# A macaron transformer block on one core: quantise phase rebuilt per matrix, feed-forward rows normalised further ahead

### Which function is being tuned?

```python
def _layernorm(x, axis=-1, eps=1e-05):
    m = jnp.mean(x, axis=axis, keepdims=True)
    v = jnp.var(x, axis=axis, keepdims=True)
    return (x - m) / jnp.sqrt(v + eps)

def absmean_quant(w):
    scale = jnp.mean(jnp.abs(w))
    mask = (jnp.abs(w) >= scale * 0.7).astype(w.dtype)
    return jnp.sign(w) * mask

def _L0_ffn_ref(x, w1, b1, w2, b2):            # w1 1024 x 256, w2 256 x 1024
    h = jnp.einsum('bsd,fd->bsf', x, absmean_quant(w1)) + b1
    h = jax.nn.gelu(h, approximate=False)
    return jnp.einsum('bsf,df->bsd', h, absmean_quant(w2)) + b2

x = x + 0.5 * _L0_ffn_ref(_layernorm(x), ...)  # changed
x = x + _L0_attn_ref(_layernorm(x), ...)       # 16 heads, causal
x = x + 0.5 * _L0_ffn_ref(_layernorm(x), ...)  # changed
x = x + 0.5 * _L1_ffn_ref(_layernorm(x), ...)  # 8 experts, top 2
x = x + _L1_attn_ref(_layernorm(x), ...)       # retention
x = x + 0.5 * _L1_ffn_ref(_layernorm(x), ...)
```

### Which lines change?

The weights, their absolute values and the quantised results are handled one matrix at a time, each with its own load semaphore and sum; ternary values come from the stored absolute values and a sign of plus or minus a half, and ScalarE copies w1's transposes out. The constants in the attention buffers are set by a DMA and by VectorE instead of GpSimd. The first group is normalised, split, transposed and copied within the quantise phase. In both feed-forward phases the bias is added by two bf16 matmuls per group into the accumulating banks, ScalarE makes the high part of the rows, the low part is made by GpSimd (first feed-forward) or VectorE (second), the two parts have a PSUM bank each, and each piece of work on the next group comes a step or more sooner. VectorE makes the rest of a GELU chunk before those pieces.

```diff
+ROW_BANK = 6
+
+
+def turn_rows(pe, m, yp, part):
+
+    bank = m.ps[:, ROW_BANK + part, :].bitcast(F16)
+    for k in range(KD):
+        for i in range(GT):
+            j = k * GT + i
+            last = pe.transpose(bank[:, j * P:(j + 1) * P], yp[:, part, i, k * P:(k + 1) * P], m.ident16[:])
+    return last
+
+
+def copy_rows(nc, m, yT, slot, part):
+
+    return nc.vector.tensor_copy(yT[:, slot, part].rearrange("p k t -> p (k t)"), m.ps[:, ROW_BANK + part, :].bitcast(F16))
+
+
+def row_buffers(sb):
+
+    return (sb("ffn_y", [P, GT, D], F32), sb("ffn_y_parts", [P, 2, GT, D], F16),
+            sb("ffn_yT", [P, 2, 2, KD, GT * P], F16))
+
+
...
-            sp.dma_start(m.ident[:], a["c_ident"]).then_inc(loaded.sem, 16)
-            sp.dma_start(w1n[:], a["L0_ffn_w1"].rearrange("(c p) d -> p c d", p=P)).then_inc(loaded.sem, 16)
-            sp.dma_start(w2n[:], a["L0_ffn_w2"].rearrange("(c p) f -> p c f", p=P)).then_inc(loaded.sem, 16)
-            sp.dma_start(m.b1T[:], a["L0_ffn_b1"].rearrange("(c p) -> p c", p=P), allow_slow_non_contiguous=True).then_inc(loaded.sem, 16)
-            sp.dma_start(m.b2h[:], a["L0_ffn_b2"].rearrange("(a d) -> a d", a=1).broadcast_to([P, D])).then_inc(loaded.sem, 16)
+            sp.dma_start(m.ident[:], a["c_ident"]).then_inc(loaded1.sem, 16)
+            sp.dma_start(w1n, a["L0_ffn_w1"].rearrange("(c p) d -> p c d", p=P)).then_inc(loaded1.sem, 16)
+            sp.dma_start(w2n, a["L0_ffn_w2"].rearrange("(c p) f -> p c f", p=P)).then_inc(loaded2.sem, 16)
+            sp.dma_start(m.b1T[:], a["L0_ffn_b1"].rearrange("(c p) -> p c", p=P), allow_slow_non_contiguous=True).then_inc(filled.sem, 16)
+            sp.dma_start(m.b2n[:], a["L0_ffn_b2"].rearrange("(a d) -> a d", a=1).broadcast_to([BIAS_ROWS, D])).then_inc(filled.sem, 16)
             sp.wait_ge(xs.sem, 16)
             sp.dma_start(m.x[:, GT:, :], h[:, GT:, :]).then_inc(xs.sem, 16)
+            sp.wait_ge(ones_set.sem, 1)
+            ones = m.onesb[0:PARTS, None, :].broadcast_to([PARTS, STEP_BUFFERS * HG * S // P, P])
+            sp.dma_start(m.over.Kp[QK:QK + PARTS].rearrange("q r h (n t) -> q (r h n) t", t=P), ones).then_inc(set_rows.sem, 16)
...
-            nc.gpsimd.memset(m.over.Kp[QK:QK + PARTS], 1.0).then_inc(cleared.sem, 1)
-            pool.wait_ge(cleared.sem, 1)
-            nc.gpsimd.memset(m.over.V[:, :, :, HD:HP], 0.0).then_inc(cleared.sem, 1)
-            pool.wait_ge(cleared.sem, 2)
-            nc.gpsimd.memset(m.over.V[:, :, :, HD:HD + 1], 1.0).then_inc(cleared.sem, 1)
+            link = linker(pool, pchain)
             pool.wait_ge(var.sem, 1)
-            refine_root(nc, linker(pool, pchain), m.var[:, 0:GT], m.rstd[:, 0:GT], m.nt[:, 0:GT]).then_inc(rstd.sem, 1)
+            refine_root(nc, link, m.var[:, 0:GT], m.rstd[:, 0:GT], m.nt[:, 0:GT]).then_inc(rstd.sem, 1)
+            pool.wait_ge(yhigh.sem, 1)
+            nc.gpsimd.tensor_tensor(yp[:, 1], y[:], yp[:, 0], ALU.subtract).then_inc(ylow.sem, 1)
 
         @block.scalar
         def _(act):
-            act.wait_ge(loaded.sem, loaded.at(80))
-            nc.scalar.activation(absw[:], w1n[:].rearrange("p c d -> p (c d)"), ACT.Abs,
-                                 accum_out=rows[:, 0:1]).then_inc(summed.sem, 1)
-            act.wait_ge(summed.sem, summed.at(1))
-            nc.scalar.activation(absw[:], w2n[:].rearrange("p c d -> p (c d)"), ACT.Abs,
-                                 accum_out=rows[:, 1:2]).then_inc(summed.sem, 1)
+            for n, (w, ready) in enumerate(((w1n, loaded1.at(32)), (w2n, loaded2.at(16)))):
+                act.wait_ge((loaded1, loaded2)[n].sem, ready)
+                w_ = w.rearrange("p c d -> p (c d)") if n == 0 else w.rearrange("p c f -> p (c f)")
+                nc.scalar.activation(absw[:, n], w_, ACT.Abs, accum_out=rows[:, n:n + 1]).then_inc(summed.sem, 1)
+            act.wait_ge(normed.sem, 1)
+            nc.scalar.copy(yp[:, 0], y[:]).then_inc(yhigh.sem, 1)
+            for n in range(2):
+                act.wait_ge(tdone.sem, tdone.at(n + 1))
+                nc.scalar.mul(m.w1qT[:, n, :], ps[:, 1 + n, :].bitcast(F16), 2.0).then_inc(copied1.sem, 1)
 
         @block.tensor
         def _(pe):
 
-            pe.wait_ge(summed.sem, summed.at(2))
-            pe.wait_ge(chain.sem, chain.at(1))
-            pe.matmul(ps[:, 0, 0:2], m.ones[:], rows[:], start=True, stop=True).then_inc(total.sem, 1)
-
-            for n in range(4):
-                pe.wait_ge(quant.sem, quant.at(n // 2 + 1))
-                if n >= 2:
-                    pe.wait_ge(tcopied.sem, tcopied.at(n - 1))
-                bank = ps[:, 1 + n % 2, :].bitcast(F16)
+            for n in range(2):
+                pe.wait_ge(summed.sem, summed.at(n + 1))
+                pe.wait_ge(chain.sem, chain.at(1))
+                pe.matmul(ps[:, 5 * n, 0:1], m.ones[:], rows[:, n:n + 1], start=True, stop=True).then_inc(total.sem, 1)
+
+            def turn_weights(n):
+                bank = ps[:, 1 + n, :].bitcast(F16)
                 for j in range(8):
                     if n < 2:
                         src = q1[:, j, n * P:(n + 1) * P]
@@ -248,51 +284,67 @@
                     last = pe.transpose(bank[:, j * P:(j + 1) * P], src, m.ident16[:])
                 last.then_inc(tdone.sem, 1)
 
+            pe.wait_ge(quant.sem, quant.at(1))
+            turn_weights(0)
+            turn_weights(1)
+            for part, ready in enumerate((yhigh, ylow)):
+                pe.wait_ge(ready.sem, 1)
+                turn_rows(pe, m, yp, part).then_inc(yturned.sem, 1)
+            pe.wait_ge(quant.sem, quant.at(2))
+            turn_weights(2)
+            turn_weights(3)
+
         @block.vector
         def _(dve):
             link = linker(dve, chain)
 
             link(nc.vector.memset(m.ones[:], 1.0))
+            nc.vector.memset(m.onesb[:], 1.0).then_inc(ones_set.sem, 1)
+            link(nc.vector.memset(m.over.V[:, :, :, HD:HP], 0.0))
+            link(nc.vector.memset(m.over.V[:, :, :, HD:HD + 1], 1.0))
 
             dve.wait_ge(xs.sem, 16)
-            stats, aggregate, _ = layer_norm_steps(nc, dve, m, link, m.x[:, 0:GT, :], None, GT, YS)
+            stats, aggregate, apply = layer_norm_steps(nc, dve, m, link, m.x[:, 0:GT, :], y, GT, YS)
             stats()
             aggregate().then_inc(var.sem, 1)
-            dve.wait_ge(loaded.sem, loaded.at(80))
+            dve.wait_ge(loaded1.sem, loaded1.at(32))
             link(nc.vector.tensor_copy(m.ident16[:], m.ident[:]))
-            link(nc.vector.tensor_scalar(m.b2h[:], m.b2h[:], 0.5, None, ALU.mult))
-            dve.wait_ge(total.sem, total.at(1))
-            link(nc.vector.tensor_scalar(thr[:, 0:2], ps[:, 0, 0:2], 1.0 / (F0 * D), 0.7, ALU.mult, ALU.mult))
-            link(nc.vector.tensor_scalar(thr[:, 2:4], thr[:, 0:2], -1.0, None, ALU.mult))
-
-            for n, (w, q) in enumerate(((w1n, q1), (w2n, q2))):
-                w_, q_ = w[:].rearrange("p c d -> p (c d)"), q[:].rearrange("p c d -> p (c d)")
-                link(nc.vector.tensor_scalar(below[:], w_, thr[:, 2 + n:3 + n], None, ALU.is_le))
-                ins = nc.vector.scalar_tensor_tensor(out=q_, in0=w_, scalar=thr[:, n:n + 1], in1=below[:],
-                                                     op0=ALU.is_ge, op1=ALU.subtract)
-                if n == 1:
-                    link(ins)
-                    ins = nc.vector.tensor_scalar(q_, q_, 0.5, None, ALU.mult)
-                ins.then_inc(quant.sem, 1)
-                dve.wait_ge(quant.sem, quant.at(n + 1))
-            for n in range(4):
-                dve.wait_ge(tdone.sem, tdone.at(n + 1))
-                bank = ps[:, 1 + n % 2, :].bitcast(F16)
-                if n < 2:
-                    ins = nc.vector.tensor_copy(m.w1qT[:, n, :], bank)
-                else:
-                    ins = nc.vector.tensor_copy(m.w2qT[:, :, (n - 2) * P:(n - 1) * P],
-                                                bank.rearrange("p (f q) -> p f q", f=NF))
-                ins.then_inc(tcopied.sem, 1)
+
+            def signs(w, q):
+                link(nc.vector.tensor_scalar(q, w, 0.0, 0.5, ALU.is_ge, ALU.subtract))
+
+            def ternary(n, q):
+                dve.wait_ge(total.sem, total.at(n + 1))
+                t = thr[:, n:n + 1]
+                link(nc.vector.tensor_scalar(t, ps[:, 5 * n, 0:1], 1.0 / (F0 * D), 0.7, ALU.mult, ALU.mult))
+                link(nc.vector.tensor_scalar(t, t, 1e-37, None, ALU.max))
+                nc.vector.scalar_tensor_tensor(out=q, in0=absw[:, n], scalar=t, in1=q, op0=ALU.is_ge,
+                                               op1=ALU.mult).then_inc(quant.sem, 1)
+            q1_, q2_ = q1[:].rearrange("p c d -> p (c d)"), q2[:].rearrange("p c f -> p (c f)")
+            signs(w1n.rearrange("p c d -> p (c d)"), q1_)
+            dve.wait_ge(rstd.sem, 1)
+            apply().then_inc(normed.sem, 1)
+            ternary(0, q1_)
+            dve.wait_ge(loaded2.sem, loaded2.at(16))
```

(196 more changed lines are left out.)

32 lines of the change are left out of this document (21 added, 11 removed).

### What does the profiler show before the change?

The page is one execution under the profiler, slowest core; times in us unless marked ns, Lnnn a source line. Parts: engine busy times, 40 slices in busy tenths (PEclk is TensorE's granted clock), DMA queues, the critical chain, the costliest instruction groups (busy, mean ns, idle before and its releaser), DMA issues. The chain is left out here.

```text
span 1564.3 us, 32717 instructions
## 1 busy us (share of the span) xinstructions
PE 1196.2 (76%) x11892; PEld 833.9 (53%) x11892; DVE 1159.5 (74%) x2338; ACT 670.8 (43%) x1532; POOL 567.5 (36%) x759
## 2 busy tenths in 40 slices
PE   2785659999998766537999993888888337999991
PEld 1453424444443533326999991444444137989990
DVE  7656766777772478776888884899898576788884
ACT  1452115666667366524665661111111025655560
POOL 6313410000000166323555532565666513444430
PEclk9998888999999888857999996999999758999996
DMA  4001850343300143312111113111100012111115
GB/s 149 1 1 40 129 114 2 56 59 51 43 2 1 55 138 122 123 55 65 45 44 47 47 34 118 35 34 35 34 28 21 3 55 69 44 45 42 47 34 172
DMA packets 63555, 87.58 MB, mean 56 GB/s; under 512 B 10658, under 2 KB 43490, under 8 KB 63330
## 3 DMA queue, kind: packets, MB, share of 16 engines
q1 hardware_dynamic: 53794, 63.77, 16.2%
q0 software_dynamic: 7488, 20.46, 4.1%
q10 hardware_dynamic: 2176, 2.10, 0.4%
HBM read 63.29 MB, written 22.81 MB: 55 GB/s over the span
## 5 line engine op out<-in xcount | busy, mean ns | idle before, releaser
L1436 ACT ACTIVATE ex_gelu<-ps,ex_biases 128x128 f32<-128x128 f32 x624 | 177.9, 368 | 190.1 <-PE ps L1392 189.3
L841 DVE TENSOR_REDUCE at_max_pieces<-ps 128x1 f32<-128x512 f32 (+3 forms) x384 | 189.9, 550 | 65.0 <-PE ps L689 49.4
L1392 PE MATMUL ps<-ex_gelu_parts,ex_weights 128*128 128x128 f16 x3744 | 221.8, 219 | 0.2 <-DVE ex_gelu_parts L1476 0.2
L823 ACT ACTIVATE expert_weights<-ps 128x512 f32<-128x512 f32 (+3 forms) x384 | 173.1, 491 | 113.6 <-PE ps L702 75.0
L1392 PEld LDWEIGHTS ps<-ex_gelu_parts,ex_weights 128*128 128x128 f16 x3744 | 212.3, 98 | 0.6 <-DVE ex_gelu_parts L1476 0.5
L1472 DVE COPY ex_weights<-expert_weights 128x2048 f16 (+1 forms) x234 | 199.2, 879 | 1.1 <-issue 1.1
L1370 POOL DMA_INDIRECT moe_out<-ex_out,slot_outputs x78 | 94.1, 1207 | 232.7 <-DVE ex_out L1509 232.7
L1364 POOL DMA_INDIRECT ex_rows<-moe_rows,slot_tokens x78 | 124.2, 1593 | 87.7 <-POOLq L1057 60.0
L150 POOL TENSOR_TENSOR newton<-rstd 128x4 f32<-128x4 f32 x36 | 10.9, 303 | 384.9 <-DVE rstd L144 382.9
L686 PE MATMUL ps<-expert_weights 96*128 96x512 bf16 (+3 forms) x384 | 117.7, 336 | 23.8 <-DVE at_max_pieces L841 16.5
L1392 PE MATMUL ps<-ex_yT,ex_weights 128*128 128x128 f16 x1872 | 120.4, 222 | 15.5 <-DVE ex_yT L1482 14.4
(11 more groups left out here) (249 smaller groups left out, 2205.5 us busy)
## 6 DMA issues: line engine op xcount, KB each, us to landing
ew_raw<-in_L_ffn_W SPq DMA_DIRECT2D x32, 512.0 KB, 3.8
expert_weights<-qk_parts SPq DMA_DIRECT2D x96, 128.0 KB, 6.6
qk_parts<-pr_parts SPq DMA_DIRECT2D x16, 384.0 KB, 2.5
moe_rows<-rt_rows SPq DMA_DIRECT2D x8, 512.0 KB, 3.0
re_expert_rows<-moe_out SPq DMA_DIRECT2D x16, 256.0 KB, 2.7
re_rotation<-in_c_rotation SPq DMA_DIRECT2D x16, 256.0 KB, 2.5
co_rows<-moe_out SPq DMA_DIRECT2D x16, 256.0 KB, 4.6
w_natural<-in_L_ffn_w SPq DMA_DIRECT2D x2, 1024.0 KB, 7.5
```

The source lines that it names most:

```text
L823: nc.scalar.activation(E[:, (s * NU + u) % 2, hh, j * P:GW], ps[:, SB + n % NSB, j * P:GW], ACT.Exp, scale=HD ** -0.5).then_inc(ex.sem, 1)
L841: nc.vector.tensor_reduce(mx[:, s % 2, hh * BT + i, bk:bk + 1], ps[:, max_bank(c), 0:width(pieces[n])], AX.X, ALU.max).then_inc(mxd.sem, 1)
L1392: last = pe.matmul(bank[:, mo * P:(mo + 1) * P], w[:, pw, k, mo * P:(mo + 1) * P], act[:, pa, k, :], start=(k == 0 and n == 0), stop=(k == ...
L1436: last = nc.scalar.activation(g32[:, n, c, :], bank[:, c * P:(c + 1) * P], ACT.Gelu, bias=bb[:, par, n, c:c + 1], scale=scale)
```

### What were the times without the change?

| | us |
|---|---|
| median of 3 runs | 1565.47 (1563.86 to 1565.86) |
| the profiled execution's own time | 1566.1 |
| its span | 1564.3 |
| TensorE busy | 1196.2 (76%) |
| VectorE busy | 1159.5 (74%) |
| quantise phase and first rows: start to first up projection | 36.74 |
| first feed-forward: first up projection to start of the last sum into x | 36.74 to 117.53 |
| second feed-forward: first normalising to start of the last sum into x | 536.34 to 655.41 |
| steady step of the first feed-forward, GELU start to GELU start | 65.10 to 66.83 |
| rest of one GELU chunk on VectorE (L529), median | 0.691 |
| fp16 cast of a group's rows on VectorE (L480), shortest and longest | 0.694 and 2.853 |
| fp16 rest of a group's rows on VectorE (L484), shortest and longest | 1.218 and 3.249 |

### What was predicted before the run?

The prediction took the kernel, where the change acts, to be a chain, not a busy engine; 12 + 14 + 20 + 1 = 47 us less gave 1518 us, range 1505 to 1534.

### What happened to the run time?

New time over old: 0.9692, so faster.

The changed kernel took 1517.77 us in the median of 4 runs (1515.77 to 1518.15), the kernel before 1565.66 us on the same chip (1563.86 to 1566.84): a ratio of 0.9692, 95% interval 0.9676 to 0.9709. The forecast was 1518. The profiled execution took 1515.77 us.

What follows compares the result with a forecast made beforehand.

Steps and rivals of the forecast that it cites:

- The quantise phase: Up to the first up projection: separate load semaphores and first rows handled beside move its start from 36.74 to near 24.5, 12 us less.
- The first feed-forward: Its groups take 21.8 us against 13.9 for eight steady steps; 3 times 4.8, about 14 us less.
- The step that failed: First feed-forward: the new order leaves transposes (1.2), bias matmuls (0.4) and perhaps 1.5 us waiting per group.
- the 7.9 us a group above the steady steps: First feed-forward, three times over: TensorE's waits for split and copied rows, with VectorE's cast stretched from 0.69 to 2.85 us.
- The second feed-forward: Groups fall from 27.5 to about 21 us, 3 times 6.5 or about 20 us less.
- 1 at its start: Start of the second feed-forward: 1 us less because the first split no longer runs beside the bias sum.
- A group takes 27.5 us: Second feed-forward before the change: the group length read from the profile, with eight steps of 2.18 us being 17.4.
- The bound by ScalarE: Second feed-forward: ScalarE bounds the eight steps of 2.18 us, 17.4 a group, and gains a copy of about 1.05 us.
- Nothing later is touched: After the changed phases: the prediction counted no gain or loss there.
- The way to a slower kernel: Group-end waits stay as GpSimd's low part holds VectorE's rests, and quantising gains nothing: some 8 us more, near 1573; chance 0.02.

### Why the forecast held, and which of its steps did not

**The cause.** The largest single part of the gain is the output bias leaving GpSimd. Moved alone into the kernel before, as two bf16 matmuls per group, it brought 1567.32 us to 1540.37 (ratio 0.9842, 0.9821 to 0.9863); in the traces it is 22.8 of the 46.2 us that the changed stretches gave. The sum of 2.86 us ran beside VectorE's cast of the same rows, which took 2.85 us there and 0.69 us without it. The rest of the GELU chunk (what is left over when the chunk is rounded to fp16) stood behind that cast on VectorE, and ScalarE and TensorE stood behind the rest. TensorE's stand between turning the two fp16 parts of the next rows, for the copy out of their one PSUM bank, fell with it from 2.53 to 0.96 us. In the second feed-forward GpSimd makes those rests itself, and the sum took 3.4 us a group of its time. The Trainium skill, page "SBUF — State Buffer", section "Who interferes with whom", says that VectorE in a 2-port mode and GpSimd exclude each other for a whole instruction; the trace agrees, as the cast ended 0.56 us after the sum did. The share depends on what else is changed: put back into the changed kernel, where the cast is on ScalarE, the sum cost 12.2 us (1530.22 us, ratio 0.9772), 3.2 of them in the first feed-forward. How much the cast moved alone would have given beside the old sum was not measured.

**The quantise phase**, forecast 12 us: the first up projection moved from 36.74 to 25.73 us, 11.0 less. The forecast named separate loads and the first rows handled alongside, and did not weigh them. With only those rows put back at the head of the feed-forward, the first up projection started at 27.44, so they are 1.7 us of it. In that kernel the rows began at 20.58 us, against 28.80 before, so 8.2 us come from the weights being done sooner; the other 1.1 is the row work itself, where before the fp16 rest of the rows took 3.25 us beside the bias sum and then 1.23. The 8.2 us were not taken apart by runs. The traces show that the absolute values start 3.5 us sooner (8.20 against 11.73), and that VectorE's first pass over weights starts at 8.70, before any mean is known, and not at 16.91, behind the means of both matrices. VectorE's last copy was forecast to end near 23 us and ended at 25.41. 1.9 us of that are VectorE's sign pass over w2, which took 3.15 us beside GpSimd's making of the second fp16 part of the rows, and 1.22 us in the kernel without those rows in the phase: a stretch like that of the cast.

**The first feed-forward**, forecast 14 us, measured 11.9. The group length was misread: the two GELUs at 57.68 and 79.45 us are the eighth of their groups, not the first. By the first ones (38.66, 59.89, 81.19, 102.17) the groups took 21.2, 21.3 and 21.0 us, not 21.8. After, they take 17.0, 17.1 and 17.1, as forecast. The term is 12.3 for the three groups, less the 0.4 us that the bias matmuls cost the last one.

**The step that failed** is the one that laid the gain of this feed-forward on the new order, each piece of work on the next rows a step or more sooner. The forecast took the 7.9 us a group above the steady steps as TensorE's waits for the split and copied rows, and said that the new order should leave only the transposes, the bias matmuls and 1.5 us of waiting. The time came out, the reason did not. With the old order put back into the changed kernel it took 1517.26 us, ratio 0.9676 (0.9654 to 0.9698) against 0.9692 (0.9676 to 0.9709), no difference, and its groups took 16.4 us, less than 17.1. With the old order, one bank and only the bias moved, a group took 17.5 us: 3.6 of the 4.1 us came with the sum and the cast that it stretched, which the forecast mentioned only beside the waits and gave no price. Putting both parts of the rows into one bank again costs this feed-forward 4.0 us with the new order (73.5 against 69.5) and 3.9 with the old (71.5 against 67.6).

**The second feed-forward**, forecast 20 us and 1 at its start, measured 21.7 and 1.6. Two errors offset each other. "A group takes 27.5 us" ran from the first GELU of a group (546.21) to the eighth (573.75); the groups took 29.7, 30.1 and 30.4. And the 21 us a group forecast for after came out as 18.6, 24.7 and 24.5: the forecast had GpSimd's refining of the inverse root hold up its rests, but allowed too little for it, as ScalarE waits 4.5 and 3.8 us for those rests in the second and third group. With the old order put back the groups took 21.0, 23.1 and 23.4, the same in sum within 0.5 us, and ScalarE waited 1.3, 2.7 and 2.2 us for them: the new order moved that wait and did not shorten it. Of the 21.7 us, 9.4 came with the bias alone, 6.5 with the cast moved to ScalarE, and 5.8 with the new order or the second bank, of which one is enough: order put back alone gave 89.7 us, the bank alone 90.7, both together 95.8, against 90.0 changed and 111.7 before.

**The bound by ScalarE** stood for the steady step, 2.18 us in the second feed-forward in both kernels, and for the first group: eight steps and the added cast of 1.05 us make 18.5, and it took 18.6. The next two groups stand 6 us above that bound.

**"Nothing later is touched"** held in the code. The traces show 4.4 us less there, but attention and the rest vary by 6.6 us (1322.1 to 1328.7) over eight traces of the same code, so no cause is claimed.

**The way to a slower kernel** was that GpSimd, making the second fp16 part of the rows, would hold VectorE's rests. It does: the rest of a GELU chunk takes up to 1.49 us beside it instead of 0.69. But it does so once a group in the first feed-forward, and ScalarE's wait at the group's eighth GELU is still 1.02 us, not 4.64.

**How near the number came** is in part luck. The four terms were 12, 14, 20 and 1 us and measured 11.0, 11.9, 21.7 and 1.6: they missed both ways, and their sum, 46.2 against 47, hides it. The medians lie 47.9 us apart.

### What carries over to other kernels?

An elementwise pass on GpSimd whose result is needed only much later can still set the pace: look for instructions of VectorE that take several times their shortest duration, and see what GpSimd runs just then and who stands behind them. A bias that joins an accumulation in PSUM as two matmuls lengthened one step in eight by 0.43 us (from 1.74 to 2.17, 87.49 to 89.66), and takes no time of VectorE and GpSimd after nine small GpSimd instructions that prepare its parts once (25.69 to 31.10 us). Before a group's length is multiplied, count its steps: the wait that is easiest to see is often ahead of the last step, not the first.

### What did the runs show of the hardware?

Some long stops cost TensorE twice. In the kernel before it stood 0.85 us, made one part's transposes in 0.6 us and stood 2.5 us for the shared bank; behind that, the four matmuls of an up projection took 1.91 us in place of 1.03, and the granted clock was 0.50 of full speed from 56.00 to 58.00 us, the 1.2 GHz level, where it had been 1.00, the 2.4 GHz level, until 55.00. Behind the 6.7 us wait for GpSimd in the changed kernel it was 0.50 from 545.80 to 550.00. Behind a wait of 1.88 us in the changed kernel (ahead of 37.30 us) it stayed 1.00 and the same four matmuls took 1.03. The two timelines, before and changed:

```profile
55.73 1.91 PE L405 MATMUL ps<-ffn_yT,w1qT 128*128 128x512 f16 x4
```

```profile
545.87 1.89 PE L479 MATMUL ps<-w2qT,ffn_g_parts 128*128 128x256 f16 x8 [6.68 <-POOL ffn_g_parts L427]
...
547.55 1.91 PE L466 MATMUL ps<-ffn_yT,w1qT 128*128 128x512 f16 x4
```

So a part of what the removed waits gave is clock: over the first feed-forward it rose from 0.94 to 1.00, over the second from 0.81 to 0.89. With the bias alone moved it was 1.00 and 0.86.

VectorE and GpSimd still get in each other's way in the changed kernel: in the second feed-forward VectorE's split of 128x1024 expert weights takes 1.21 us at its shortest and 1.63 on average, beside GpSimd's rests, and before it took 1.42 on average.

The effects did not add. The bias sum was worth 22.8 us in the changed stretches when taken from the kernel before and 12.2 us when put back into the changed one, and neither order nor bank cost the second feed-forward more than 0.7 us until both were old, which cost 5.8.
